# Two transformer layers on eight cores: Gelu read from PSUM, heads paired in 32 rows, masks moved to ScalarE, new order

## The edit

The scale and bias of the first bitlinear leave VectorE: TensorE first writes bias divided by scale into the bank (a diagonal matrix of the inverse scales times the bias rows), adds the quantised product, and ScalarE takes Gelu of scale times PSUM. The feed-forward's x is centred only, and rstd goes into the scales. Two heads share 32 rows of PSUM: the values are laid out with zeros so that two accumulated products fill rows 0 to 8 and 16 to 24; the copy and the transposes are halved. The masks of the keys of units 0 and 1 are made by ScalarE in four scaled copies. All five lists of calls and the list of banks are in a new order. Of the lists the starts and the feed-forward's end are shown.

```diff
-HEAD = DH + 1
-VALUES = (H - 1) * HEAD + 32
+KEYS_ON_ACT = (0, 1)
+PAIR = 16
+VALUES = PAIR + H * 32
...
+        per_head = [V[L][:, :, PAIR:].rearrange("p b (h x) -> p b h x", h=H) for L in range(2)]
-        oT = [sb(f"oT{i}", [128, ROWS, 128]) for i in range(2)]
+        oT = [sb(f"oT{i}", [128, PAIRS, 128]) for i in range(2)]
...
             def constants(i):          # GpSimd
-                buffer, value = [(ones, 1.0), (V[L][:, :, H * HEAD:VALUES], 1.0), (msplit[:, :, :].bitcast(F32), 0.0),
-                                 (absmax[:, :, :], 1.0), (ones, 1.0), (V[L][:, :, H * HEAD:VALUES], 1.0)][i]
+                buffer, value = [(msplit[:, :, :].bitcast(F32), 0.0), (absmax[:, :, :], 1.0), (V[1][:, :, :], 0.0),
+                                 (per_head[0][:, :, :, DH], 1.0), (per_head[1][:, :, :, DH], 1.0)][i]
...
-            constants_small(); constants(0); constants(1); constants(2); constants(3); constants(4); constants(5)
-            norm_eps(0, 0); inverse_std(0, 0); spread_pick(); mask_keys(0); norm_eps(0, 1); mask_queries(0)
-            mask_keys(1); inverse_std(0, 1); norm_eps(0, 2); norm_eps(0, 3); inverse_std(0, 2); inverse_std(0, 3)
+            norm_eps(0, 0); constants_small(); inverse_std(0, 0); constants(0); constants(1); spread_pick()
+            norm_eps(0, 1); inverse_std(0, 1); constants(2); mask_queries(0); constants(3); norm_eps(0, 2)
+            inverse_std(0, 2); norm_eps(0, 3); inverse_std(0, 3); mask_queries(1); mask_keys(2); constants(4)
...
             def weighted(u, p):        # TensorE
-                for r in range(2 * p, 2 * p + 2):
-                    for i in range(PER_ROW):
-                        h = PER_ROW * r + i
-                        mm = pe.matmul(bank("o", u)[32 * i:32 * i + 32, 128 * r:128 * r + 128], V[L][:, s, h * HEAD:h * HEAD + 32],
-                                       P[u % 4][:, h, :], start=True, stop=True, skip_group_check=True)
+                for a in range(2):
+                    for i in range(4):
+                        h = 8 * p + 2 * i + a
+                        first = PAIR + 32 * h - PAIR * a
+                        mm = pe.matmul(bank("o", u)[32 * i:32 * i + 32, 128 * p:128 * p + 128],
+                                       V[L][:, s, first:first + 32], P[u % 4][:, h, :], start=(a == 0), stop=(a == 1),
+                                       skip_group_check=True)
...
             def turn_o(u):
-                for j in range(ROWS):
+                for j in range(PAIRS):
                     mm = pe.transpose(bank("o", u)[:, j * 128:(j + 1) * 128], oT[u % 2][:, j, :], ident)
...
+            def ffn_bias(s):
+                pe.matmul(bank("fh", s), diagonal[s][:, :], fb1[:, :], start=True, stop=False, skip_group_check=True)
             def ffn_up(s):
-                pe.matmul(bank("fh", s), fxqT[s][:, :], fw1q[:, :], start=True, stop=True).then_inc(f_h_ps, 1)
+                pe.matmul(bank("fh", s), fxqT[s][:, :], fw1q[:, :], start=False, stop=True, skip_group_check=True
+                          ).then_inc(f_h_ps, 1)
...
+            keep_warm(9, "xn", 0); turn_xn(0); project_k(0); project_q(0); project_k(1); scores(0); turn_xn(1)
+            project_k(2); project_v(0); project_q(1); turn_max(0); scores_turned(0); scores(1); turn_xn(2)
...
+            scores(7); turn_max(6); weighted(5, 0); weighted(5, 1); scores_turned(6); turn_o(5); ffn_bias(0)
+            turn_on(5); turn_max(7); weighted(6, 0); weighted(6, 1); scores_turned(7); turn_o(6); project_out(5)
+            ffn_turn_x(0); turn_on(6); weighted(7, 0); weighted(7, 1); project_out(6); ffn_up(0); turn_o(7)
+            turn_on(7); ffn_turn_x(1); project_out(7); ffn_bias(1); ffn_up(1); ffn_bias(2); ffn_turn_x(2)
+            ffn_up(2); ffn_bias(3); ffn_turn_x(3); ffn_turn_h(0); ffn_up(3); ffn_turn_h(1); ffn_down(0)
+            ffn_down(1); ffn_turn_h(2); ffn_turn_h(3); ffn_down(2); ffn_down(3)
...
+            def mask_keys_act(u):      # ScalarE
+                for i in range(PER_ROW):
+                    mm = act.activation(K4[u][:, i, :], K[L][:, s, :], ACT.Copy, scale=hmask[:, i:i + 1])
+            def ffn_diagonal(s):
+                act.activation(diagonal[s][:, :], ident, ACT.Copy, scale=inverse_out[:, s:s + 1]).then_inc(f_diagonal, 1)
             def ffn_gelu(s):
-                act.activation(hact[s % 2][:, :], hpre[s][:, :], ACT.Gelu).then_inc(f_gelu, 1)
+                act.activation(hact[s % 2][:, :], bank("fh", s), ACT.Gelu, scale=outscale_x[:, s:s + 1]
+                               ).then_inc(f_gelu, 1)
...
-            first_table(); xnT_out(0); v_out(0); xnT_out(1); mT_out(0); exps(0, 0); exps(0, 1); xnT_out(2)
+            xnT_out(0); first_table(); mask_keys_act(0); xnT_out(1); mT_out(0); v_out(0); mask_keys_act(1)
+            exps(0, 0); exps(0, 1); xnT_out(2); oT_out(0); xnT_out(3); onT_out(0); mT_out(1); exps(1, 0)
...
-            ffn_x_out(0); onT_out(5); oT_out(6); exps(7, 0); exps(7, 1); gelu_table(); oT_out(7); ffn_gelu(0)
-            onT_out(6); ffn_x_out(1); ffn_round(0); onT_out(7); ffn_gelu(1); ffn_h_out(0); ffn_round(1)
-            ffn_x_out(2); ffn_h_out(1); ffn_x_out(3); ffn_gelu(2); ffn_gelu(3); ffn_h_out(2); ffn_h_out(3)
+            exps(7, 1); ffn_x_out(0); onT_out(6); oT_out(7); gelu_table(); ffn_gelu(0); onT_out(7)
+            ffn_diagonal(1); ffn_x_out(1); ffn_diagonal(2); ffn_round(0); ffn_gelu(1); ffn_x_out(2)
+            ffn_diagonal(3); ffn_gelu(2); ffn_round(1); ffn_x_out(3); ffn_gelu(3); ffn_h_out(0); ffn_h_out(1)
+            ffn_h_out(2); ffn_h_out(3)
...
+            def zero_values():         # VectorE
+                dve.memset(V[0][:, :, :], 0.0).then_inc(v_zeroed, 1)
+            def ffn_centre(s):
+                dve.tensor_scalar(fxn[s][:, :], X[s], moments[:, 3, s, 0:1], None, ALU.subtract).then_inc(f_xn, 1)
-            def ffn_hidden(s):
-                dve.scalar_tensor_tensor(hpre[s][:, :], bank("fh", s), outscale[:, 0, s:s + 1], fb1[:, :], ALU.mult,
-                                         ALU.add).then_inc(f_hpre, 1)
+            def ffn_x_largest(s):
+                dve.tensor_scalar(largest[:, s:s + 1], absmax[:, 0, s:s + 1], rstd[:, 3, s:s + 1], EPS, ALU.mult, ALU.max
+            def ffn_x_scale(s):
+                dve.tensor_scalar(scale_x[:, s:s + 1], inverse_x[:, s:s + 1], rstd[:, 3, s:s + 1], QB, ALU.mult, ALU.mult
+            def ffn_x_outscale(s):
+                dve.tensor_scalar(outscale_x[:, s:s + 1], largest[:, s:s + 1], wscale[:, 0:1], 1.0 / QB, ALU.mult,
+                dve.reciprocal(inverse_out[:, s:s + 1], outscale_x[:, s:s + 1]).then_inc(f_x_inverse_out, 1)
...
-            norm_stats(0, 0); norm_moments(0, 0); normalise(0); rotate_k(0); rotated_k(0); rotate_q(0)
-            norm_stats(0, 1); rotated_q(0); norm_moments(0, 1); rotate_k(1); rotated_k(1); norm_stats(0, 2)
-            norm_stats(0, 3); maxima(0, 0); maxima(0, 1); normalise(1); max_high(0); norm_moments(0, 2)
+            zero_values(); norm_stats(0, 0); norm_moments(0, 0); normalise(0); rotate_k(0); rotated_k(0)
+            rotate_q(0); norm_stats(0, 1); rotated_q(0); norm_moments(0, 1); rotate_k(1); rotated_k(1)
+            normalise(1); maxima(0, 0); maxima(0, 1); max_high(0); max_low(0); norm_stats(0, 2); rotate_q(1)
```

More of the change, by code:

```diff
@@ L214, in build @@
         hqT = [sb(f"hqT{i}", [128, FC, 128], BF16) for i in range(2)]
+        largest = sb("largest", [128, B])
+        inverse_x = sb("inverse_x", [128, B])
+        scale_x = sb("scale_x", [128, B])
+        outscale_x = sb("outscale_x", [128, B])
+        inverse_out = sb("inverse_out", [128, B])
+        diagonal = [sb(f"diagonal{s}", [128, 128]) for s in range(B)]
         xb = sb("xb", [128, B, D])
@@ L262, in build @@
         k4_ready = sem("k4_ready")
+        k4_on_act = sem("k4_on_act")
         v_ps = sem("v_ps")
@@ L351, in layer1_run, with rounded @@
             return sum(L for L, _, _ in KEYS[:j])
+        def rounded(s):
+            if s in ROUND_ON_DVE:
+                return f_hr_dve, ROUND_ON_DVE.index(s) + 1
+            return f_hr, s + 1 - sum(v < s for v in ROUND_ON_DVE)
         def expert(g, e):
@@ L581, in keep_warm @@
                     pe.wait_ge(warm_ready, 1)
[L582 to L585, removed]
+                for used, times in held_before(use):
+                    if unseen(pe, used, times):
+                        pe.wait_ge(used, times)
                 for _ in range(n):
-                    pe.matmul(bank(*use), warm[:, :], warm[:, :].unsqueeze(1).broadcast_to([128, 4, 128]), start=True,
-                              stop=True)
+                    pe.matmul(bank(*use)[:, 0:512], warm[:, :], warm[:, :].unsqueeze(1).broadcast_to([128, 4, 128]),
+                              start=True, stop=True)
             def turn_xn(u):
@@ L675, in scores @@
                     pe.wait_ge(q_ready, u + 1)
-                if unseen(pe, k4_ready, u + 1):
-                    pe.wait_ge(k4_ready, u + 1)
```

(103 more changed lines are left out.)

196 lines of the change are left out of this document (81 added, 115 removed), and 29 rows, old and new, of the table BANKS.

## The computation

```python
# x, ctx: (32, 128, 128) f32; 16 heads of 8; LN = layernorm without weights
# layer 0
q, k, v = rope(split(LN(x) @ Wq)), rope(split(ctx @ Wk)), split(ctx @ Wv)
x = x + merge(softmax(q @ k.T / sqrt(8)) @ v) @ Wo
# top-2 of 8 experts, gate weights renormalised; h = relu(LN(x) @ W1[e] + b1[e]), y = h @ W2[e] + b2[e]
x = x + sum_e(comb[:, e] * y_e)
# layer 1: the same attention with biases, key kept only where q - 64 <= k <= q
x = x + window_attention(LN(x), ctx) @ o_w.T + o_b
# ternary weights, rows quantised to 8 bits (absmax scale, clipped at EPS)
def bitlinear(x, W, b):
    w_scale = clip(mean(abs(W)), EPS)
    Wq = clip(round(W / w_scale), -1, 1) * w_scale
    x_scale = clip(max(abs(x), -1), EPS)
    return (clip(round(x * (127 / x_scale)), -128, 127) * x_scale / 127) @ Wq.T + b
x = x + bitlinear(gelu(bitlinear(LN(x), W1, b1)), W2, b2)       # 128 -> 512 -> 128
```

## Baseline

| | before |
|---|---|
| time, median of 3 | 121.15 us (120.95 to 121.84) |
| profiled execution, its own time | 121.37 us |
| its span (slowest core, 6) | 119.6 us |
| spans of the cores | 117.4 to 119.6 us |
| TensorE, VectorE, ScalarE, GpSimd busy | 99.8, 75.3, 55.2, 51.2 us |
| expert hidden product L841, 128x256 f32 | x64, 15.1 us, mean 381 ns |
| oT transpose L762, 128x128 f32 | x32, 5.1 us, mean 281 ns; four of unit 6 span 0.66 us |
| oT copy L997, 128x512 f32 | x8, mean 584 ns |
| mask of keys L460, 128x512 f32, GpSimd | x8, mean 1040 ns |
| first pair of maxima starts | 10.79 us |

### Its profile

The page is one execution under the profiler, slowest core; times in us unless marked ns, Lnnn a source line. Parts: engine busy times, 40 slices in busy tenths (PEclk is TensorE's granted clock), DMA queues, the critical chain, the costliest instruction groups (busy, mean ns, idle before and its releaser), DMA issues.

```text
span 119.6 us, 2784 instructions; the slowest of 8 cores (117.4 to 119.6 us)
## 1 busy us (share of the span) xinstructions
PE 99.8 (83%) x1059; PEld 68.5 (57%) x1061; DVE 75.3 (63%) x243; ACT 55.2 (46%) x118; POOL 51.2 (43%) x98
## 2 busy tenths in 40 slices
PE   6859489979999999999999999996799895545151
PEld 2347244735687888899997959654335563323030
DVE  0259974789824354462733747869859346988951
ACT  4001133217696673536356326176144869535430
POOL 5258491151672696020491021999980003440000
PEclk9999955799999999999999999999999999955555
DMA  3999996400000000000000000000000000000001
GB/s 63 194 294 304 307 324 173 120 3 0 5 0 0 5 0 3 3 0 5 0 0 0 0 5 0 0 3 5 0 0 5 0 5 0 0 0 22 22 0 44
DMA packets 2460, 5.73 MB, mean 48 GB/s; under 512 B 272, under 2 KB 1424, under 8 KB 2192
## 3 DMA queue, kind: packets, MB, share of 16 engines
q1 hardware_dynamic: 2448, 5.57, 16.4%
HBM read 5.30 MB, written 0.26 MB: 47 GB/s over the span
## 4 chain that ended last, share of the span: by engine, by line
PE 42%; DVE 30%; POOL 7%; issue 5%; ACT 5%; DMA 5%; another core or an unknown queue 3%; SPq 1%; DVEq 0%; ACTq 0%
DVE nmax L1156 10%; PE PS L841 9%; PE PS L856 8%; PE PS L695 5%; DMA pack_c<-in_pack_c 5%; PE PS L727 3%; PE PS L650 2%; PE PS L753 2%; DVE Q L1150 2%; POOL Kmasked L460 2%; DVE xn L1103 2%; ACT P L988 2%; DVE absmax L1329 2%; DVE hpre L1323 2%
## 5 line engine op out<-in xcount | busy, mean ns | idle before, releaser
L1156 DVE TENSOR_REDUCE nmax<-PS 128x8 f32<-128x1024 f32 x16 | 19.0, 1214 | 5.9 <-PE PS L695 5.9
L988 ACT ACTIVATE P<-PS 128x1024 f32<-128x1024 f32 x16 | 15.5, 1021 | 13.7 <-PE PS L735 13.7
L1028 ACT ACTIVATE hid<-PS,pack_f 128x256 f32<-128x256 f32 x32 | 13.3, 471 | 13.1 <-PE PS L841 12.9
L856 PE MATMUL PS<-pack_h,hid 128*128 128x128 f32 x128 | 15.8, 276 | 0.0
L856 PEld LDWEIGHTS PS<-pack_h,hid 128*128 128x128 f32 x128 | 15.2, 192 | 1.0 <-ACT hid L1028 0.8
L841 PE MATMUL PS<-xgT,pack_g 128*128 128x256 f32 x64 | 15.1, 381 | 0.0
L471 POOL TENSOR_TENSOR Qmasked<-Q,pack_c 128x512 f32<-128x512 f32 x8 | 8.3, 1040 | 10.9 <-DVE Q L1150 10.9
L841 PEld LDWEIGHTS PS<-xgT,pack_g 128*128 128x128 f32 x64 | 11.6, 190 | 1.3
L695 PE MATMUL PS<-Kmasked,Q 32*128 32x512 f32 x64 | 10.1, 701 | 1.0 <-DVE Q L1150 1.0
L753 PE MATMUL PS<-P,V 128*32 128x128 f32 x256 | 10.0, 295 | 0.1
L441 POOL TENSOR_SCALAR var_eps<-moments 128x1 f32<-128x1 f32 x16 | 3.4, 220 | 15.5 <-DVE moments L1098 15.3
(11 more groups left out here) (167 smaller groups left out, 186.0 us busy)
## 6 DMA issues: line engine op xcount, KB each, us to landing
pack_g<-in_pack_g SPq DMA_DIRECT2D x1, 1024.0 KB, 10.2
pack_h<-in_pack_h SPq DMA_DIRECT2D x1, 1024.0 KB, 12.7
pack_j<-in_pack_j SPq DMA_DIRECT2D x1, 834.5 KB, 15.3
pack_i<-in_pack_i SPq DMA_DIRECT2D x1, 512.0 KB, 13.2
pack_b<-in_pack_b SPq DMA_DIRECT2D x1, 320.0 KB, 4.5
pack_e<-in_pack_e SPq DMA_DIRECT2D x1, 320.0 KB, 7.1
pack_c<-in_pack_c SPq DMA_DIRECT2D x1, 260.0 KB, 5.5
fb<-in_fb SPq DMA_DIRECT2D x1, 256.0 KB, 16.4
```

Of the source, the lines that this page charges most:

```text
L856: mm = pe.matmul(bank("y", g, e)[:, b * 128:(b + 1) * 128], hid[expert(g, e) % HID_BUFFERS][:, c, b, :], w2[:, e, c, :], start=(c == 0), s ...
L988: act.activation(P[u % 4][:, 8 * p:8 * p + 8, :], bank("turned", u, p).rearrange("p (h q) -> p h q", h=8), ACT.Exp).then_inc(exp_ready, 1)
L1028: act.activation(hid[expert(g, e) % HID_BUFFERS][:, c, 0:n, :], bank("hid", g, e)[:, c * n * 128:(c + 1) * n * 128].rearrange("p (b q) -> ...
L1156: dve.tensor_reduce(nmax[:, u, 8 * p:8 * p + 8], bank("max", u, p).rearrange("p (h k) -> p h k", h=8), AX.X, ALU.max, negate=True).then_in ...
```

## On the chip

Change in run time: -2.9%.

| | before | after |
|---|---|---|
| time, median | 121.19 us (120.95 to 121.84, 4 runs) | 117.80 us (117.61 to 118.15, 4 runs) |
| ratio, 95% interval | | 0.9707 (0.9656 to 0.9758) |
| spans of the cores in the profiled execution | 117.4 to 119.6 us | 113.8 to 116.2 us |
| mean granted clock of the cores | 0.907 to 0.932 | 0.969 to 0.984 |
| first maxima start (median of the 8 cores) | 10.70 us | 12.05 us |

The lower six rows are medians over the eight cores of the profiled execution, read from each core's timeline.

The account below looks back on a forecast made before the run. It took the middle as bound by TensorE's work and the end by a chain through VectorE's order. 121.15 - 0.8 (middle) - 2.3 (end) + 0.4 (start) gave about 118.5 us, range 115.3 to 121.6 us.

Parts of the forecast that it names:

- the end: Last stretch, taken as bound by a chain through VectorE's order: table load and VectorE's removed work together, -2.3 us.
- The share of VectorE's work that lies on the path: End: four products from PSUM go, 2.9 us, against 1.2 us of small operations; some 0.8 us of the difference on path.
- The load of Gelu's table behind the copy: End, ScalarE: copy of the last weighted values comes ahead of the table load; last residual about 1.5 us sooner.
- The other three bias products mostly fall into TensorE's idle time: End, TensorE: the bias products after the first mostly fill idle time; no separate size given.
- The start: Kernel's start: warming products run later, first transpose slips 3 us, most won back; net 0 to +1.5 us, taken +0.4.
- late warming: Start: nine warming products wait behind the first variance, running from about 4.1 to 8.1 us instead of 0.98 to 5.00.
- The middle: TensorE-bound stretch: halved transposes save 1.0 to 1.6 us, first bias product (estimated 0.9 us) gives some back; net -0.8 us.

## Afterwards

### Why the prediction was right about the time, and which steps missed

The prediction was 118.5 us (115.3 to 121.6); the time is 117.80 us against 121.19 us, ratio 0.9707. The main cause of the gain is that the scale and bias of the feed-forward's first product left VectorE: with them put back, in the new order, the kernel took 120.28 us, ratio 0.9998, and nothing of the gain was left. What this shows is that the gain needs this move. That the move alone would bring it in the old order was not tried, and a second part is needed too: with the load of Gelu's table put back ahead of the last copy of weighted values, 1.1% of the 2.9% was left. The two losses add up to more than the gain, so they are not shares of it. All of the net gain lies behind the exponentials of unit 7, the last unit of attention: from their start to the last output ("the end") the cores' median is 20.64 us before and 17.32 us after.

- **The share of VectorE's work that lies on the path was mis-sized, and this is the step that failed most.** The prediction set 2.9 us of removed work against 1.2 us of new small operations and put about 0.8 us of the difference, 1.7 us, on the path; with the load it had 2.3 us for the end, and the end gained 3.3 us. The difference itself was right: VectorE was busy for 16.1 us of the end before and for 14.5 us after (medians). The share was not. Of two kernels that both have the new order, no bias products and the lower clock, the one with the four operations back on VectorE has it busy for 17.0 us instead of 14.5 us, and its end is 2.35 us longer (19.90 against 17.55 us). VectorE was busy for 3.6 to 4.0 us of each 4.0 us there, so nearly every microsecond given to it came back as time.
- **The load of Gelu's table behind the copy came out nearly in size, but partly by luck.** The prediction had the last residual about 1.5 us sooner; it came 1.7 us sooner (8.12 to 6.41 us behind the start of unit 7's exponentials). But this was called the gain of one move. Putting the load back in the changed kernel took back 0.65 us of it, and putting the four operations back on VectorE 0.3 us; what is left belongs to VectorE's new order, which was not undone by itself. In time, putting the load back cost 1.4 us (119.20 us). Making the same swap in the kernel before made it slower, 122.25 us, ratio 1.0088 (1.004 to 1.0137), because its list of VectorE had the first hidden row's maximum ahead of the denominators that the copy feeds. The Trainium skill, page "ScalarE: Activation LUTs", section "What ACT_TABLE_LOAD costs", gives 1283 ns for the load itself; the trace agrees with 1.28 us. It adds a drain of about 1380 ns, which this trace does not show: on core 0 of the kernel before the load began at 96.86 us, 0.02 us behind the exponentials, and the next activation began 0.01 us behind the load.
- **"The other three bias products mostly fall into TensorE's idle time" held on six of eight cores, as far as the runs show it.** Without any bias product the kernel took 117.12 us, ratio 0.9718, the same within the interval; the second Gelu comes 8.21 us behind unit 7's exponentials with and without them (medians), and the last two come no sooner without. Each product took 1.0 to 1.1 us at the high clock (the estimate for the first was 0.9 us). They do one thing more, which the prediction left out: they keep the granted clock at 1.00 (2.4 GHz), where without them, behind three products in the stretch from 102 to 106 us, it fell to 0.50 (1.2 GHz). Products and clock together are worth 0.2 us of the end (17.55 against 17.32 us); their single shares were not separated. On two cores of the changed kernel the clock fell all the same, to 0.68 and 0.69 from 100 to 104 us; there the second bias product took 2.04 and 2.05 us and the end 18.1 us instead of 17.1 to 17.3 us. In the kernel before, 22 extra products alone kept the clock up and were worth 0.5% (ratio 0.9947, 0.9903 to 0.9991). The Trainium skill, page "TensorE: Matmul & The Clock Gate", section "What's actually happening", ties the clock to what the engine did just before; the traces agree.
- **The start was worse than said.** The prediction had a loss of 0 to 1.5 us and took 0.4 us, "most is won back". On the median core the first transpose came 2.7 us later (5.02 to 7.75 us), the first maxima 1.35 us and the first exponentials 1.4 us later, so half was won back. The step that failed is that the new order would make up for most of the late warming inside the start. The masks did leave GpSimd, but the new clearing of layer 1's values went there instead and held up the second normalisation: 1.85 us for an operation of 0.34 us, so that the second transpose came no sooner than before (13.24 against 13.35 us). With the warming products early again the maxima of the median core came 1.95 us sooner, but the first exponentials only 0.4 us. On three cores the gain passed through and unit 7's exponentials came 1.2 to 2.5 us sooner; on three others TensorE waited for that same normalisation and then ran at half the clock. Those runs give no ratio (115.71 us in the one that can be compared).
- **The middle gained more than said.** The prediction had 0.8 us from the halved transposes less the first bias product; its own terms, 1.0 to 1.6 us less 0.9 us, give 0.1 to 0.7 us. From the first exponentials to the last, the distance fell from 78.89 to 77.29 us, 1.6 us (17.80 and 95.09 against 16.40 and 95.29). All of it was there by the last Relu of the experts (72.19 us before, 71.90 us after); from there to unit 7's exponentials the kernels take 23.1 and 23.2 us, although four units there have halved transposes (0.44 us instead of 0.66 us) too. What of the gain is the pairing of heads and what the order was not tried.

So the forecast of the time is right with luck in it. The start missed by 1.0 us to the one side and the middle by 0.8 us to the other, together -0.2 us where -0.4 us was predicted, and the end gained 1.0 us more than its 2.3 us.

What stays open: the worth of Gelu from PSUM in the old order, of VectorE's new order by itself, of the heads' pairing, and of the early warming as a time.

### What to carry to other kernels

Where one engine is full for a whole stretch, as VectorE was here at 3.6 to 4.0 us of each 4.0 us, price work taken from it at its full time, and do not discount it as if half of it fell into waits: the estimate put 0.8 us of 1.7 us on the path, and in the trial 2.35 us of 2.45 us lay there. A swap of two calls on one engine is only worth something if the list of the engine that takes the result has the taker in time; try it together with that list, as it can cost as much as it may bring. Work put into an engine's idle time can leave it when the clock falls: a bias product of 1.1 us became one of 2.0 us on two cores and stood on the path there. After a fast kernel is rearranged, look at its first 20 us again: a clearing or a constant that moved is cheap by its own duration and may still hold up the one operation that everything waits for.

### What the runs showed of the hardware

GpSimd's clearing held up an operation of VectorE with one large SBUF input. The clearing of 128x2112 ran from 11.87 to 13.72 us and VectorE's normalisation from 11.95 to 13.80 us, 1.85 us where the one of unit 2 takes 0.34 us. The maxima, which read PSUM, took their usual 1.2 us each over the same time. In the kernel before, the addition of the second keys took 1.12 us instead of 0.28 us beside GpSimd's mask of 1.04 us. The Trainium skill, page "SBUF — State Buffer", section "SBUF: two separate sides", calls the pair of ports that the two engines share an exclusive lock held for a whole instruction, with the loser blocked; both places in the traces agree.

TensorE's clock differs from core to core within one execution. In the kernel before, core 6 had a granted clock of 0.72 from 12 to 24 us and reached unit 7's exponentials at 97.12 us, while core 0 had 1.00 and reached them at 94.90 us. In the changed kernel, core 3 had 0.50 from 14 to 16 us and reached them at 97.08 us, the others at 94.47 to 95.51 us. The time is that of the slowest core, and in both profiled executions this was the core with the early dip.
